# Weight-first opening, gates from unnormalised rows, and a flat expert loop in a graph and mixture-of-experts kernel

## The chip, the cores and the metric

The kernel runs on one core of a Trainium2 chip. The metric is device time in microseconds (us) of one execution. A core has a tensor engine (TensorE, PE), a vector engine (VectorE, DVE), a scalar engine (ScalarE, ACT), GpSimd (POOL) and a sync engine (SyncE, SP) that here only issues DMAs. Each runs its own program in order; semaphores tie them together.

## The reference

`x` is 2048 x 512 float32, `adj` 2048 x 2048. A quantised graph layer and a top-1 mixture of 8 experts, each added to its input:

```python
def _layernorm(x): return (x - mean(x)) / sqrt(var(x) + 1e-5)

# graph layer, on layernorm(x)
w_norm   = (weight - mean(weight)) / std(weight, ddof=1)
weight_q = _weight_quant(w_norm, wgt_alpha, 3)            # 7 levels each way
xq       = _act_quant(input, act_alpha, 4)                # 15 levels
support  = relu(matmul(xq / act_delta, weight_q / wgt_delta) * act_delta * wgt_delta)
output   = matmul(adj / asf, _act_quant(support, act_alpha2, 4) / support_delta) * asf * support_delta
x = x + output
# experts, on layernorm(x)
probs      = softmax(tokens @ gate_w)                     # 512 x 8
expert_idx = argmax(probs)
pos        = cumsum(one_hot(expert_idx)) - 1              # slot in the expert, CAP = 640
h          = relu(expert_input @ w1[e])                   # 512 x 2048
x          = x + probs[expert_idx] * (h @ w2[e])          # 2048 x 512
```

## The kernel before

Tokens are 16 tiles (`NT`) of 128 rows. Float32 products that need accuracy are made of two parts, `hi` (the rounded value, written by ScalarE) and `lo` (the rest, written by VectorE), so each product of two such operands takes three matmuls, and one with a matrix of small integers two.

**Opening.** SyncE issues, in this order, the scales, the gate matrix, the first four tiles of `x`, the weight, the other x tiles and four adjacency items (L274 to L281). VectorE takes the statistics of x tiles 0 to 3 (`tile_stats`, L638), then those of the weight (L668), the row scales (`row_scales`, L652), the weight's mean and deviation with two TensorE matmuls (L987), and codes the weight in three passes over 2,048 columns (L683 to L685). The loop over t (L687 on VectorE, L446 on ScalarE, L1011 on TensorE) then normalises and codes one tile of x (L695), transposes it (L1016), multiplies it by the weight (`support`, L991) and codes the result into `S`. The first three rows of the adjacency product are made inside this loop (`head_rows`).

**Adjacency product.** Twelve more tiles of output rows run in `group_b`, 32 matmuls each (`adj_rows`, L1055). After each tile VectorE's `post` (L724) forms `x1 = acc * k_out + x` (L728), its statistics, the reciprocal root (`rsqrt`, with ScalarE's `sd_rows`) and the normalised rows in `xn_ring` (L741). In the next tile, TensorE transposes these rows (`gate_in`), ScalarE copies them (`xn1T_copy`) and TensorE multiplies by the gate (`gate_out`). GpSimd writes x1 to `out_rows` and the normalised rows to `xn_rows` (`rows_dma`). While the last tiles run, the first expert items are loaded and split.

**Routing.** `choose` (L780) finds each token's expert, `choices` (L1102) counts the tokens ahead of it with matmuls, `assign_slots` (L794) turns that into a slot, and `tokens` (L1113) scatters token numbers to slots by a one-hot product. This is done for tiles 0 to 11 (`EARLY`) beside the last adjacency tiles: `choose` after `post(13)`, `choices` after tile 14, `assign_slots` after `post(14)`, `tokens` after tile 15; and for tiles 12 to 15 afterwards. Then follow the slot indices (L864), three products for the probabilities and their scatter (L867 to L869, L1139), and a table of passes (L874 to L901). GpSimd copies indices and gathers rows (L346), TensorE transposes them (`rows_turned`), ScalarE and VectorE write the halves into `xT`.

**Experts.** One pass handles up to 320 tokens (`HALF`) of an expert; here there are 8 passes. TensorE's outer loop runs over passes p, an inner one over 4 chunks j of 512 hidden columns (L1239 to L1261). A chunk exists in five widths (256, 272, 288, 304, 320 tokens), chosen by a tree of branches (`narrowest`, L1248), the narrowest first in the code. `between(p, j)` (L1204) stands behind the five and transposes finished outputs (`final`) and the next pass's gathered rows after chunks 0, 1 and 2. Other engines run ahead or behind by semaphores; GpSimd gathers for pass p + 2 and scatters results of pass p.

## Time and profile before

| | us |
|---|---|
| median of 3 runs | 673.39 (672.86 to 673.5) |
| profiled execution | 675.87, its span 674.3 |
| opening, to the first weight product | 0 to 22 |
| graph layer's first part | 22 to 67 |
| adjacency product | 67 to 193 |
| routing, to the first expert matmul | 193 to 219 |
| expert loop | 219 to 656 |
| last outputs | 656 to 674 |

TensorE is busy 89% of the span, VectorE 61%, ScalarE 44%, GpSimd 16%. Busy shares are averages over these stages. The chain of waits gives, for each stretch of time, the work that the end hung on; "issue" in it is time in which an engine waited for nothing that the profile shows. The granted clock is TensorE's, 1.00 being 2.4 GHz and 0.50 1.2 GHz.

### The profile page before, as it was taken

Reading aid. Unit: us, or ns where it says so; the run is one execution under the profiler, and the core shown is the slowest. Engines: PE = TensorE matmul, PEld = TensorE weight load, DVE = VectorE, ACT = ScalarE, POOL = GpSimd, SP = SyncE. Lnnn points to the kernel's source line nnn. Section 1 sums busy time; section 2 is a strip of 40 time slices with the busy share of each in tenths; the row PEclk is TensorE's granted clock in tenths of the full one; section 3 lists DMA queues with packets and bytes.
Section 4 is the critical chain, followed back from the end, with each engine's and each line's share of the span. In section 5 each row is a group of like instructions: output and inputs, shape, how many; then the busy total and the mean of one; then the engine's idle time right before and its main releaser. Section 6 shows DMA issues by size and latency. Waiting matters only on the chain.

```text
span 674.3 us, 13468 instructions
## 1 busy us (share of the span) xinstructions
PE 603.3 (89%) x4232; PEld 562.4 (83%) x4233; DVE 411.3 (61%) x842; ACT 296.9 (44%) x577; POOL 107.1 (16%) x148
## 2 busy tenths in 40 slices
PE   0699999999974899999999999989999999999991
PEld 0477778888864789999999999879999999989990
DVE  6897685666567445665666666546556666656531
ACT  1688363333220345544554544435454544544420
POOL 1000021111112301001400400400130140140021
PEclk9899989999985889999999999999999999999996
DMA  8504485445111534453553555533473375345110
GB/s 337 224 1 170 160 304 196 182 176 187 64 64 28 185 125 145 183 219 136 198 232 153 193 204 200 185 143 136 163 269 146 144 257 199 141 175 204 54 35 35
DMA packets 20311, 110.44 MB, mean 164 GB/s; under 512 B 4285, under 2 KB 4285, under 8 KB 9408
## 3 DMA queue, kind: packets, MB, share of 16 engines
q1 hardware_dynamic: 12528, 89.15, 34.4%
q0 software_dynamic: 7760, 20.99, 9.0%
q8 instruction: 14, 0.23, 0.2%
q14 instruction: 9, 0.07, 0.0%
HBM read 100.29 MB, written 13.63 MB: 169 GB/s over the span
## 4 chain that ended last, share of the span: by engine, by line
PE 82%; DVE 9%; issue 4%; ACT 2%; DMA 1%; POOL 0%; SPq 0%; DVEq 0%; ACTq 0%; POOLq 0%
PE row_acc L1167 30%; PE y_acc L1178 29%; PE row_acc L1058 12%; PE tp L1157 2%; PE y_acc L1005 2%; PE tp L1149 2%; PE y_acc L1052 2%; DVE bn L643 1%; PE row_acc L995 1%; PE tp L1042 1%; ACT hi L432 1%; DVE lo L591 1%; DMA x<-x_rows 1%; PE row_acc L1139 1%; PE tp L1016 1%
## 5 line engine op out<-in xcount | busy, mean ns | idle before, releaser
L1167 PE MATMUL row_acc<-S,hi 128*128 x1024 | 203.1, 295 | 12.7 <-issue 12.1
L1178 PE MATMUL y_acc<-fr,hi 128*128 128x256 f32 (+3 forms) x1024 | 196.3, 288 | 0.0
L1167 PEld LDWEIGHTS row_acc<-S,hi 128*128 128x128 f32 x1024 | 164.7, 193 | 19.4 <-issue 19.1
L747 DVE TENSOR_TENSOR lo<-raw,hi 128x512 fp32r<-128x512 f32 x256 | 165.5, 688 | 2.7
L1178 PEld LDWEIGHTS y_acc<-fr,hi 128*128 128x128 f32 x1024 | 161.0, 190 | 0.0
L1167 PE MATMUL row_acc<-S,lo 128*128 x512 | 148.8, 291 | 0.0
L1178 PE MATMUL y_acc<-fr,lo 128*128 128x256 f32 (+3 forms) x512 | 147.1, 287 | 0.0
L489 ACT ACTIVATE hi<-raw 128x512 fp32r<-128x512 f32 x256 | 146.3, 623 | 0.0
L965 DVE SCALAR_TENSOR_TENSOR fr<-row_acc,fr 128x320 fp32r<-128x320 f32 x128 | 62.7, 490 | 121.4 <-ACT fr L568 121.4
L568 ACT ACTIVATE fr<-row_acc 128x320 fp32r<-128x320 f32 x128 | 56.1, 438 | 158.5 <-PE row_acc L1167 157.8
L1167 PEld LDWEIGHTS row_acc<-S,lo 128*128 128x128 f32 x512 | 98.9, 193 | 0.0
L1178 PEld LDWEIGHTS y_acc<-fr,lo 128*128 128x128 f32 x512 | 97.2, 190 | 0.0
L1058 PE MATMUL row_acc<-S,hi 128*128 128x512 f32 x208 | 84.8, 408 | 0.0
L1058 PE MATMUL row_acc<-S,lo 128*128 128x512 f32 x208 | 82.4, 396 | 0.0
L401 POOL DMA_INDIRECT out_rows<-fb,idx_s x24 | 23.7, 986 | 287.9 <-DVE fb L929 287.3
L591 DVE SCALAR_TENSOR_TENSOR lo<-raw,con,hi 128x512 fp32r<-128x512 f32 x64 | 44.6, 746 | 7.3 <-ACT hi L432 7.1
L536 ACT ACTIVATE S<-tp 128x512 f32 (+3 forms) x27 | 14.2, 527 | 78.2 <-PE tp L1149 78.2
L1058 PEld LDWEIGHTS row_acc<-S,hi 128*128 128x128 f32 x208 | 39.7, 191 | 7.9
L1058 PEld LDWEIGHTS row_acc<-S,lo 128*128 128x128 f32 x208 | 39.7, 191 | 7.8
L432 ACT ACTIVATE hi<-raw,con 128x512 fp32r<-128x512 f32 x64 | 42.0, 712 | 5.6 <-PE y_acc L1005 5.5
L916 DVE TENSOR_TENSOR S<-tp,S 128x512 f32 (+3 forms) x27 | 16.3, 603 | 34.4 <-ACT S L536 34.4
L929 DVE SCALAR_TENSOR_TENSOR fb<-tp,p_s,fb 128x512 f32<-128x512 f32 (+1 forms) x24 | 17.8, 745 | 19.8 <-PE tp L1157 19.7
(168 smaller groups left out, 501.1 us busy)
## 6 DMA issues: line engine op xcount, KB each, us to landing
raw<-experts SPq DMA_DIRECT2D x64, 1024.0 KB, 5.2
raw<-adj_tiles SPq DMA_DIRECT2D x16, 1024.0 KB, 5.1
x<-x_rows SPq DMA_DIRECT2D x4, 1024.0 KB, 9.9
out_rows<-x POOLq DMA_DIRECT2D x16, 256.0 KB, 2.4
xn_rows<-fb POOLq DMA_DIRECT2D x16, 256.0 KB, 2.3
fb<-gnn_weight SPq DMA_DIRECT2D x1, 1024.0 KB, 6.9
fb<-xn_rows,idx_g POOLq DMA_INDIRECT x27, 3.4
fb<-out_rows,idx_s POOLq DMA_INDIRECT x24, 4.3
```

What stands on the lines that cost most here:

```text
L401: nc.gpsimd.indirect_dma_start(out=out[:, :], out_offset=bass.IndirectOffsetOnAxis(ap=idx_s[0:n, c:c + 1], axis=0), in_=xres[0:n, c, :], i ...
L432: nc.scalar.activation(piece(hi, slot, j), piece(raw, slot, j), ACT.Copy if scale is None else ACT.Identity, scale=1.0 if scale is None el ...
L489: nc.scalar.activation(piece(hi, slot, j), piece(raw, item % RING, j), ACT.Copy).then_inc(hi_ready, 1)
L568: nc.scalar.activation(h_hi[:, s % 2, :], row_acc[s % 2][:, 0:HALF], ACT.Relu) \
L591: v.scalar_tensor_tensor(out=piece(lo, slot, j), in0=a, scalar=scale, in1=b, op0=ALU.mult, op1=ALU.subtract).then_inc(lo_ready, 1)
L747: v.tensor_tensor(piece(lo, slot, j), piece(raw, item % RING, j), piece(hi, slot, j).bitcast(F32), ALU.subtract).then_inc(lo_ready, 1)
L916: v.tensor_tensor(x_lo, tp[(c + 1) % 2][:, 0:KD * n].rearrange("p (k n) -> p k n", k=KD), x_hi.bitcast(F32), ALU.subtract).then_inc(xt_lo, 1)
L929: v.scalar_tensor_tensor(out=xres[0:n, c, :], in0=tp[c % 2][0:n, :], scalar=p_s[0:n, c:c + 1], in1=xres[0:n, c, :], op0=ALU.mult, op1=ALU. ...
L965: v.scalar_tensor_tensor(out=h_lo[:, s % 2, :], in0=row_acc[s % 2][:, 0:HALF], scalar=0.0, in1=h_hi[:, s % 2, :].bitcast(F32), op0=ALU.max ...
L1058: last = mm(row_acc[j % 2][:], part[:, j, jt * P:(jt + 1) * P], S[:, jt, :], start=(jt == 0 and part is hi), stop=(jt == NT - 1 and part i ...
L1167: last = mm(row_acc[i % 2][:, 0:w], a[:, 0, at:at + P], b(k, w), start=(k == 0 and m == 0), stop=(k == KD - 1 and m == 2))
L1178: last = mm(y_acc[k][:, 0:w], a[:, 1, at:at + P], b[:, i % 2, 0:w], start=False, stop=False, skip_group_check=True)
```

## The change

**Opening.** The weight is loaded in two halves ahead of x, the first x group in two halves, the gate after them. VectorE takes the weight's statistics first and puts the x statistics between the steps of the weight's mean and deviation; the row scales follow the weight's scale. VectorE codes three quarters of the weight, the last two passes after the first x tile's codes; GpSimd codes the last quarter. In the loop the statistics of tiles 4 to 7 move to t = 1 and 2.

**Routing.** The gate matrix has its column means taken off, so that gates can be taken from x1: `gate_in` transposes x1 (now in `x1_ring`; the normalised rows go to `x`), the choice is made on unnormalised logits, and the differences are multiplied by the reciprocal deviation (`rs_all`) before the exponential. The tiles are three parts, 0 to 11, 12 to 14, and 15. Part 1 is chosen and assigned before `post(13)`, part 2 before `post(15)`; TensorE's side of both lies inside tiles 13 and 15. Part 3 has its own short code (`choose_last`, `assign_last`). The slot index is formed by one operation (empty slots decode to 2T), and the first gather reads it without a copy. Probabilities are no longer scattered by a product: they are transposed, written to `prob_rows` and fetched by an indirect DMA per segment, three more a pass.

**Expert loop.** TensorE has one loop over 32 chunks. The transposes stand at its head (`turned_between`), the widths run from the widest down, and a chunk waits for its operand itself.

```diff
@@ sync @@
             sp.dma_start(scal[:], scal_in).then_inc(small_in, 16)
-            sp.dma_start(gate[:], gate_in).then_inc(small_in, 16)
-            for g in range(4):
+            for k in range(0, KD, 2):
+                sp.dma_start(wraw[:, k:k + 2, :], w_in[:, k:k + 2, :]).then_inc(w_in_sem[k // 2], 16)
+            for t in range(0, STEP_A, 2):
+                sp.dma_start(x[:, t:t + 2, :], x_in[:, t:t + 2, :]).then_inc(x_first[t // 2], 16)
+            sp.dma_start(gate[:], gate_in).then_inc(gate_here, 16)
+            for g in range(1, 4):
...
@@ gpsimd @@
+            pool.wait_ge(w_scaled, 1)
+            last_k = KD - 1
+            ch.then(nc.gpsimd.tensor_scalar(wraw[:, last_k, :], wraw[:, last_k, :], w_mean, w_scale, ALU.subtract,
+                                            ALU.mult))
+            ch.then(nc.gpsimd.tensor_scalar(wraw[:, last_k, :], wraw[:, last_k, :], WGT_N, -WGT_N, ALU.min, ALU.max))
+            nc.gpsimd.tensor_scalar(wq[:, last_k, :], wraw[:, last_k, :], MAGIC, MAGIC, ALU.add, ALU.subtract) \
+                .then_inc(wq_ready, 1)
...
-            nc.gpsimd.tensor_copy(idx_g[:], slot_idx[:, 0:NSEG]).then_inc(staged, 1)
-            pool.wait_ge(staged, 1)
             for c, n in enumerate(SLOT_TILES):
-                gather_dma(c, n)
+                gather_dma(c, n, slot_idx)
...
+                for c, n in enumerate(SLOT_TILES):
+                    nc.gpsimd.indirect_dma_start(
+                        out=p_s[0:n, c:c + 1], out_offset=None, in_=prob_rows[:, :],
...
@@ vector, opening @@
-            for j in range(STEP_A):
-                tile_stats(j)
...
             dve.sem_inc(w_stat_ready, 1)
-            row_scales(0)
+            tile_stats(0)
+            tile_stats(1)
...
+            tile_stats(2)
+            tile_stats(3)
+            dve.wait_ge(sd_ready, 1)
             ch.then(v.reciprocal(w_scale, w_dev[:]))
             ch.then(v.tensor_tensor(w_scale, w_scale, k_w, ALU.mult))
...
+            dve.sem_inc(w_scaled, 1)
+            row_scales(0)
+
+            wide = slice(0, KD - 1)
+            ch.then(v.tensor_scalar(wraw[:, wide, :], wraw[:, wide, :], w_mean, w_scale, ALU.subtract, ALU.mult))
...
+                if t == 0:
+                    weight_codes()
...
@@ vector, group_b @@
+                    if last and j == 1:
+                        choose(PARTS[0], 1)
+                        assign_slots(PARTS[0], 1)
+                    if last and j == 3:
+                        choose(PARTS[1], 2)
+                        assign_slots(PARTS[1], 2)
                     post(t, row_acc[j % 2], j, g)
-                    if last and j == 1:
-                        choose(slice(0, EARLY), 1)
-                    if last and j == 2:
-                        assign_slots(slice(0, EARLY), 1)
...
@@ vector, after the last tile @@
+            choose_last(NT - 1)
+            assign_last(NT - 1)
 
             dve.wait_ge(tok_done, 1)
...
+            v.tensor_scalar(slot_idx[:], tok_ps, -1.0, 2.0 * T, ALU.mult, ALU.add).then_inc(idx_ready, 1)
...
@@ tensor @@
-                pe.wait_ge(xn1_ready, step)
+                pe.wait_ge(x1_ready, step)
...
+            def tile_and_choices(t, j):
+
+                adj_rows(t, j, range(9), False)
+                gate_in(t, (j - 1) % 2, (j - 1) % RING)
+                adj_rows(t, j, range(9, 13), False)
+                choices(PARTS[0], 1)
+                adj_rows(t, j, range(13, NT), True)
+                gate_out(t)
+
+            def last_tile(t, j):
+
+                adj_rows(t, j, range(2), False)
+                gate_in(t, (j - 1) % 2, (j - 1) % RING)
+                adj_rows(t, j, range(2, 6), False)
+                gate_out(t)
+                adj_rows(t, j, range(6, 10), False)
+                choices(PARTS[1], 2)
+                tokens(PARTS[0], 1)
+                adj_rows(t, j, range(10, NT), True)
...
+            choices_before_last(NT - 1)
             gate_in(NT, 1, RING - 1)
+            tokens(PARTS[1], 2)
             gate_out(NT)
...
+            with pe.Fori(0, n_pass * NC) as qc:
+                p, j = qc // NC, qc % NC
+                turned_between(p, j)
+                n_tok = pe.snap(tokens)
...
+                    mid = (a + b + 1) // 2
+                    with pe.If(n_tok > WIDTHS[mid - 1]):
+                        widest(mid, b)
+                    with pe.Else():
+                        widest(a, mid - 1)
+                    pe.nop()
+
+                widest(0, len(WIDTHS) - 1)
```

## Rows read from the trace of the kernel before

**Rows 1.** The page: the span, and the chain's shares by engine.

```profile
span 674.3 us, 13468 instructions
...
PE 82%; DVE 9%; issue 4%; ACT 2%; DMA 1%; POOL 0%; SPq 0%; DVEq 0%; ACTq 0%; POOLq 0%
```

**Rows 2.** Windows by stage: TensorE, weight load, VectorE, ScalarE, GpSimd busy, clock, DMA.

```profile
0.00:22.00 22.00, 2.62 (x10) 2.09 (x12) 15.25 (x51) 3.95 (x7) 3.68 (x16) 1.00 0.88 357
22.00:67.00 45.00, 40.98 (x191) 32.49 (x190) 37.81 (x98) 38.10 (x62) 0.00 (x0) 0.96 0.24 96
...
200.00:219.00 19.00, 8.63 (x67) 7.80 (x67) 13.24 (x53) 1.89 (x4) 4.77 (x6) 0.50 0.09 25
219.00:233.00 14.00, 13.87 (x100) 13.62 (x100) 7.15 (x12) 5.91 (x12) 6.07 (x8) 0.84 0.65 222
233.00:239.00 6.00, 1.79 (x8) 1.42 (x8) 0.00 (x0) 0.03 (x1) 0.00 (x0) 0.85 0.01 3
239.00:656.00 417.00, 404.39 (x3186) 395.95 (x3187) 248.68 (x426) 197.98 (x405) 72.11 (x84) 0.99 0.45 171
```

**Rows 3.** The chain, opening: start us, us, what.

```profile
1.90 4.79 DMA x<-x_rows
```

**Rows 4.** The page's DMA issues: KB each, median us to landing.

```profile
fb<-gnn_weight SPq DMA_DIRECT2D x1, 1024.0 KB, 6.9
fb<-xn_rows,idx_g POOLq DMA_INDIRECT x27, 3.4
```

**Rows 5.** Timeline, opening: start us, us, engine, line, operation.

```profile
6.71 2.48 DVE L643 BATCH_NORM_STATS2 bn<-x 128x6 f32<-128x512 f32 x4 [1.16 <-DMA x<-x_rows]
...
12.50 0.18 DVE L597 RECIPROCAL aff<-sd 128x4 f32<-128x4 f32 x1 [0.25 <-DVE mv_w L670]
...
15.78 1.35 DVE L683 TENSOR_SCALAR fb<-fb,con 128x2048 f32<-128x2048 f32 x1
...
19.71 1.59 POOL L343 MEMSET fb<- 128x1536 f32 x1 [16.66 <-DVE fr L685]
...
21.10 0.48 DVE L695 TENSOR_SCALAR fb<-fb 128x512 f32<-128x512 f32 x1
```

**Rows 6.** Timeline, routing, same columns.

```profile
187.52 0.25 DVE L800 TENSOR_TENSOR key<-y_acc,mask 128x96 f32<-128x96 f32 x1
...
192.85 0.74 DVE L728 SCALAR_TENSOR_TENSOR x<-row_acc,con,x 128x512 f32<-128x512 f32 x1
...
200.44 0.19 DVE L784 TENSOR_REDUCE small<-y_acc 128x4 f32<-128x32 f32 x1 [3.77 <-PE y_acc L1052]
...
207.07 0.21 DVE L864 SCALAR_TENSOR_TENSOR slot_idx<-y_acc,empty 128x48 int32<-128x48 f32 x1
...
209.10 1.09 POOL L346 DMA_INDIRECT fb<-xn_rows,idx_g  x1 [0.92 <-POOL idx_g L369]
...
213.63 1.95 PE L1149 MATMUL tp<-ident,fb 128*128 128x128 f32 x8
...
213.87 0.20 DVE L901 CAST tab_i<-tab 128x64 int32<-128x64 f32 x1
...
217.34 0.42 DVE L916 TENSOR_TENSOR S<-tp,S 128x256 fp32r<-128x256 f32 x1 [0.41 <-ACT S L536]
...
218.87 0.79 PE L1167 MATMUL row_acc<-S,hi 128*128 x2 [1.98 <-issue]
```

**Rows 7.** The chain, expert loop: start us, us, what.

```profile
232.87 4.12 issue
...
252.36 0.30 issue
...
277.46 1.04 issue
...
448.17 2.15 issue
...
598.32 1.43 issue
```

280 lines of the change are left out of this document (167 added, 113 removed).

## The prediction

> **What bounds the kernel now.** I read the page first. The chain that ended last is 82% TensorE, and 4% of it is "issue", time in which TensorE waits for nothing that the profile shows [rows 1]. A table by stage then tells where TensorE is not the bound [rows 2]. In the first 22 us it works 2.6 us; in 200 to 219 us it works 8.6 of 19 us, with a granted clock of 0.50; in 233 to 239 us it works 1.8 of 6 us although no other engine does anything. From 22 to 67 us it is busy 41 of 45 us, and in the expert loop 404 of 417 us. So only three things can be won: the opening, the routing gap, and the gaps inside the loop. What is saved ahead of a TensorE-bound stretch arrives at the end whole. The profiled execution took 675.87 us (span 674.3), 2.48 us above the median 673.39 of the runs; I sum differences on the trace and take them from the median.
>
> **Opening.** The chain starts with the first megabyte of x, issued at 1.90 and landed after 4.79 us [rows 3]; the weight was issued at 2.36 and landed 6.9 us later, at 9.26 [rows 4]. That is 2.57 us a megabyte behind a latency of 4.79 - 2.57 = 2.2 us. VectorE takes x's four statistics (2.48 us, 0.62 each), then the weight's, the row scales from 12.50 on, and the three weight passes from 15.78; the second tile's codes come at 21.10 and end at 21.58 [rows 5]. From there TensorE goes on without an opening debt.
> After the change the weight's halves are issued at about 1.42 and 1.9 and land at 4.9 and 6.2, x's at 7.5 and 8.8. VectorE: weight statistics 4.9 to 7.4, aggregate to 7.8, x tiles 0 and 1 to 9.05 (TensorE's mean runs below), three small operations to 9.65, x tiles 2 and 3 and their aggregates to 11.3 (the second mean and ScalarE's root, about 0.9, below), weight scale to 11.7, row scales 1.25 (12.50 to 13.75 before) to 12.95, the first pass over three quarters of the weight 0.75 x 1.35 = 1.0 to 14.0, first codes 0.42 to 14.4, two passes 0.93 each to 16.3, second codes to 16.7. So 21.6 becomes 16.7; rounded down for the small gaps, **-4.8 us**. The moved tile statistics (t = 4, 5 no longer ahead of the second codes) stay inside the three steps before the next row scales. GpSimd takes the last quarter from 11.7: the nearest row is its memset of 1,536 columns, 1.59 us or 0.53 for 512 [rows 5]; three such passes are 1.6 us, and at twice that, since these also read, 3.2: done by 14.9, under VectorE's 16.3. Without that cover each late microsecond costs one. The 19 more memsets ahead of `consts` are of one to three columns and have until 7.8, when TensorE first needs `consts`. The gate's DMA now stands behind 2 MB and lands near 9; its four matmuls and the centring fall in idle time. The adjacency items are behind the same bytes as before: item 1 lands near 22.1 and is wanted near 23.0, a margin of about 1 us. Bounds: -5.5 to -3.
> The window before the weight passes shows no GpSimd work beside VectorE's. The Trainium skill (SBUF — State Buffer, Who interferes with whom) says that a VectorE instruction that uses its second port locks GpSimd out for its whole length. By it the quarter would wait for at most one 1.0 us pass and still be under cover; the sum stays.
>
> **Routing.** Before: x1 of the last tile at 192.85, normalised rows, transposes, gates, choice at 200.44, indices at 207.07, first gather at 209.10, then the probability matmuls and from 213.63 the turning of the gathered rows; the table is complete at 214.07, the last operand at 217.76, the first expert matmul at 218.87 [rows 6].
> The last adjacency tile ends *later* after the change. `assign_slots` for the first tiles took 187.52 to 192.9, 5.4 us, on VectorE [rows 6], and now stands ahead of `post(13)` while its positions come only three row blocks before that tile's end, so x1 of tile 13 comes 4 us later; ScalarE's `sd_rows(13)` then holds the expert pieces and the copy of tile 14's transposes, and I get two stalls of 0.7 us on TensorE. The gates of tile 15 (0.8), two choices (0.5 each) and the 12 token matmuls (1.5) now lie inside tile 15. x1 of the last tile starts at 196.4 instead of 192.85: +3.5. Behind it the gate path is shorter: the transposes read x1, but ScalarE's in-order queue has `sd_rows(15)` ahead of the copy, so the copy starts at x1 + 2.25, gates done at x1 + 4 to 5, against 7.55 before. Choice starts at 200.4 to 201.2: nothing won so far.
> From the choice on: four operations of one tile 0.85, one prefix matmul 0.3, seven short operations 1.35, one token matmul 0.35, one index operation 0.3, so indices at 204.0 against 207.3. The gather's index copy goes; I take half of the 1.8 us from the indices (207.28) to the gather, so first gather near 204.9 against 209.10. With 3.4 us to land [rows 4] the rows are there at 208.3; the table came 6.8 us behind the indices, of which 2.9 were the probability products that go, so with two new operations (0.5) it is ready at 208.5, and TensorE now reads it first, 208.8. Turning the rows and splitting them (213.63 to 217.76, 4.1 us), with some 0.5 for the wait on the second gather, gives the last first-pass operand at 213.4 instead of 217.8. The one probability transpose lies inside. **-4.4 us** on the operand.
>
> **Expert loop.** Three terms. (a) The first jump out of the 256-wide code to the turning code stalls 4.12 us, after 1.1 us of issue at the loop's entry (217.76 to 218.87) [rows 6, 7]. Afterwards the turning code is at the loop's head, and the widest code next to it; the 256-wide code is the far one. The same stall then falls at the entry, from about 212.6 on, beside the wait for the last operand: start near 217.2. Before, start plus stall was 218.87 + 4.12 = 222.99; of the 5.8 us, 4.4 are counted above, so **-1.4**. The clock was 0.84 and 0.85 in the two windows around these stalls [rows 2]; one slow episode instead of two saves about half of the 3 us of the second, **-1.3**. (b) Other first uses: width 288 stalled 2.15 us at 448 [rows 7] and 1.03 after it; 272 and 304 none. With far jumps forward I take one more such event, **+3.2**, bounds -3.2 to +6.4. (c) Between passes there is nothing to hide the control: gaps 1.04, 1.17, 0.67, 1.17, 0.64, 0.66, 1.43, together 6.8 us; inside a pass 0 to 0.34 follow the transposes (0.30 at 252.36) [rows 7], where the first and the last of the seven stand, and one of 24. The flat loop drops an inner exit, an outer jump, a semaphore pair and a register setup, and adds a quotient and a remainder; 0.35 of about 0.97 us, seven times, **-2.5**. In-pass the back jump moves ahead of the transposes; the sum of work is the same, I take 0, bounds -2 to +4 (24 times 0.15).
> The three extra probability gathers per pass (about 1.3 us each on GpSimd's queue) delay the next row gather by 3.9 us, in the second pass from 329 to 333, and with 3.4 us to land [rows 4] it is there at 336, wanted after the next chunk, at 343. If it were not, seven times up to 3.9 us.
> Sum: -4.8 - 4.4 - 1.4 - 1.3 + 3.2 - 2.5 = **-11.2 us**; 673.39 - 11.2 = 662.2.
>
> **Rivals.**
> 1. *Forecast*, 662.2. For it: TensorE is full behind each of the places.
> 2. *The gate path gives nothing and the code fetches are dearer*: every width stalls at first use (+3.2 more), the loop's control gives nothing (+2.5): 667.9. For it: three fetches of code surround the 448 us stall; against: 272 and 304 passed free. Added: 662.2 + 5.7.
> 3. *Fetches hidden*: no stall of a new width, control down by 0.7 each: 673.39 - 11.9 - 3.2 - 4.9 = 653.4.
> 4. *Slower: the fetch stall recurs in every turn.* A chunk of 256 now needs the head and the far end of the loop. If one of them must be fetched again each time, each of the 31 turns after the first costs 2.15 us, +66.6, less the 14.4 us of gains (4.8 + 4.4 + 1.4 + 1.3 + 2.5): 673.39 + 52.2 = 725.6. It decides once 7 turns stall (14.4 / 2.15). Against: before, head and turning code were as far apart, and from 252 to 433 no turn shows over 1.2 us. The Trainium skill (Runtime: NRT & Kernel Launch, Instruction fetch mechanics) says that a taken branch whose target lies outside the prefetched window must wait for a fetch. By that rule the kernel before would stall each turn; the trace contradicts it here except at first uses.
> 5. *The change doesn't do what it says in the routing*: ScalarE's order (`sd_rows` ahead of the copy) and late tiles 13 and 14, with stalls that bring the clock down for a few us, cost 4 more: 666.2.
>
> **How the numbers follow.** Forecast 0.58, rival 2 0.12, rival 3 0.08, rival 4 0.08, rival 5 0.12, the rest 0.02 near no change. 1, 2, 5 and part of 3 lie within 654.5 to 669. Bounds added the bad way (opening -3, widths +6.4) meet its top. Within 0.2% (1.35 us, about what can be measured here) 0.02; faster 0.90; slower 0.08.
>
> **What would show it.** Second codes at 16.7, GpSimd's quarter done before 16.3; stalls of TensorE in tiles 14 and 15 and x1 of the last tile about 1.3 us earlier than 192.85 on the new clock; indices at about 199.2, first expert matmul at 212 to 213; no 4 us gap behind the first chunk; gaps at pass ends of 0.3 to 0.8 us. Wrong it is if a late adjacency item or the GpSimd quarter holds the opening, or if gaps of 2 us stand at the head of chunks.

## The result, and the profile after

The changed kernel takes 668.64 us (median of 4 runs, 667.73 to 669.34) against 673.44 for the kernel before in the same comparison: ratio 0.9919, 95% interval 0.9897 to 0.994. That is 4.8 us, of the 11.2 that were forecast. The profiled execution took 668.80 us, its span is 667.2, so the spans differ by more than the medians, 7.1 us: the profiled execution of the kernel before was 2.4 us above its median.

The page of the kernel after: span, the queue that fetches instructions (packets, MB, share), the chain by engine, the group of up products (the matmuls with `w1`) that holds the loop's gaps (busy, mean ns, then idle time just before them).

```profile
span 667.2 us, 13600 instructions
...
q8 instruction: 12, 0.20, 0.1%
...
PE 84%; DVE 6%; issue 5%; ACT 2%; DMA 1%; POOL 0%; SPq 0%; DVEq 0%; POOLq 0%; ACTq 0%
...
L1279 PE MATMUL row_acc<-S,hi 128*128 x1024 | 200.5, 292 | 21.3 <-issue 21.3
```

The queue and the same group on the page of the kernel before:

```profile
q8 instruction: 14, 0.23, 0.2%
...
L1167 PE MATMUL row_acc<-S,hi 128*128 x1024 | 203.1, 295 | 12.7 <-issue 12.1
```

VectorE's share of the chain fell from 9% to 6% [rows 1]: 4 us less in the opening, 6 us less behind the last adjacency tile, and the rest in stretches where TensorE has work as well; "issue" rose from 4% to 5%, and TensorE's own idle time ahead of the up products rose by 8.6 us. The windows by stage of the kernel after (columns as in [rows 2]) say where:

```profile
0.00:20.00 20.00, 4.51 (x19) 3.98 (x21) 15.38 (x50) 4.66 (x7) 8.88 (x38) 1.00 0.88 340
20.00:67.00 47.00, 43.67 (x200) 34.55 (x199) 40.07 (x103) 39.18 (x63) 0.72 (x1) 0.96 0.31 125
...
201.00:211.00 10.00, 3.00 (x13) 2.16 (x13) 6.46 (x31) 1.89 (x4) 3.27 (x4) 0.50 0.16 46
211.00:220.00 9.00, 0.00 (x0) 0.00 (x0) 0.01 (x1) 0.00 (x0) 4.20 (x6) 0.50 0.25 62
220.00:224.00 4.00, 3.94 (x22) 3.94 (x23) 0.49 (x1) 0.98 (x3) 3.08 (x4) 0.62 0.47 119
224.00:650.00 426.00, 413.59 (x3277) 404.16 (x3275) 255.60 (x439) 203.40 (x417) 96.09 (x101) 1.00 0.46 173
```

From 211 to 220 us no engine but GpSimd does anything, and GpSimd's work is wanted only a pass later. The last operand of the expert loop is ready at 210.83 where it was at 217.76, and the first expert matmul comes at 220.06 where it was at 218.87 [rows 6]. What opening and routing won is spent there. The queue that fetches instructions moves 5 of its 12 packets between 211 and 225 us and none in the 440 us behind, though 31 turns of the loop still run. In the kernel before, 4 of 14 packets come between 222 and 238 us, two of them where the 4.12 us gap begins, and the last 3 between 439 and 451 us, around the 2.15 us one [rows 7]. So the long gaps are where code is being fetched; what they then depend on is for the experiments.

The opening of the kernel after (timeline; columns as in [rows 5]):

```profile
5.71 2.57 DVE L702 BATCH_NORM_STATS2 bn_w<-fb 128x6 f32<-128x512 f32 x4 [1.42 <-DMA fb<-gnn_weight]
...
12.82 2.09 POOL L366 TENSOR_SCALAR fb<-fb,con 128x512 f32<-128x512 f32 x1 [9.14 <-DVEq L719]
...
14.39 1.33 DVE L723 TENSOR_SCALAR fb<-fb,con 128x1536 f32<-128x1536 f32 x1
...
16.27 1.99 POOL L369 TENSOR_SCALAR fr<-fb 128x512 fp32r<-128x512 f32 x1
...
16.39 1.36 DVE L727 TENSOR_SCALAR fb<-fb 128x1536 f32<-128x1536 f32 x1
...
17.78 1.30 DVE L728 TENSOR_SCALAR fr<-fb 128x1536 fp32r<-128x1536 f32 x1
...
19.00 0.41 DVE L739 TENSOR_SCALAR fb<-fb 128x512 f32<-128x512 f32 x1
```

The second tile's codes begin at 19.00 instead of 21.10 [rows 5] and end at 19.41, where the forecast had their end at 16.7. The routing (timeline):

```profile
193.88 0.75 DVE L777 SCALAR_TENSOR_TENSOR fb<-row_acc,con,x 128x512 f32<-128x512 f32 x1 [1.28 <-PE row_acc L1143]
...
201.02 0.21 DVE L945 TENSOR_SCALAR slot_idx<-y_acc 128x48 int32<-128x48 f32 x1 [0.50 <-PE y_acc L1233]
...
202.21 1.11 POOL L376 DMA_INDIRECT fb<-xn_rows,slot_idx  x1 [3.35 <-DVE slot_idx L945]
...
205.31 0.20 DVE L979 CAST tab_i<-tab 128x64 int32<-128x64 f32 x1
...
210.40 0.42 DVE L993 TENSOR_TENSOR S<-tp,S 128x256 fp32r<-128x256 f32 x1 [0.41 <-ACT S L570]
...
220.06 0.79 PE L1279 MATMUL row_acc<-S,hi 128*128 x2 [9.55 <-issue]
```

The last tile's x1 is 1.03 us later on the clock of the span, the indices are 6.05 and the first gather 6.89 us earlier [rows 6]: the part of the routing that stood behind the last tile is 7 to 8 us shorter. In the loop (chain: start, us, what):

```profile
210.83 9.23 issue
...
247.11 0.37 issue
...
272.32 0.74 issue
```

The 4.12 us behind the first chunk and the 2.15 us at the first use of width 288 [rows 7] are gone, and so is the slow clock that followed each; 9.23 us at the entry have come. The gaps at the seven pass boundaries (0.74 the first) sum to 4.87 us, 6.78 before. Behind the transposes there are 24 gaps with 6.9 us in all (0.37 is one of them), before 16 with 3.9.

### The profile page after: what moved, and what is told of

It reads as the page before. It is cut to its first block, busy times and chain, and to the rows that moved or that the text cites. A ratio compares the mean times of both kernels' runs of the same rounds, so it can differ in the third digit from the quotient of the medians.

```text
span 667.2 us, 13600 instructions
## 1 busy us (share of the span) xinstructions
PE 598.7 (90%) x4240; PEld 556.4 (83%) x4241; DVE 412.1 (62%) x866; ACT 296.9 (44%) x577; POOL 136.8 (21%) x186
## 4 chain that ended last, share of the span: by engine, by line
PE 84%; DVE 6%; issue 5%; ACT 2%; DMA 1%; POOL 0%; SPq 0%; DVEq 0%; POOLq 0%; ACTq 0%
PE row_acc L1279 30%; PE y_acc L1290 29%; PE row_acc L1143 13%; PE y_acc L1090 2%; PE y_acc L1137 2%; PE tp L1269 2%; PE tp L1261 2%; PE row_acc L1080 2%; ACT hi L466 1%; DMA x<-x_rows 1%; DVE bn L679 1%; PE tp L1127 1%; DVE lo L625 1%; PE tp L1101 1%; DMA fb<-xn_rows,slot_idx 1%
## 5 line engine op out<-in xcount | busy, mean ns | idle before, releaser
L1279 PE MATMUL row_acc<-S,hi 128*128 x1024 | 200.5, 292 | 21.3 <-issue 21.3
L1290 PE MATMUL y_acc<-fr,hi 128*128 128x256 f32 (+3 forms) x1024 | 196.4, 288 | 0.0
L1279 PEld LDWEIGHTS row_acc<-S,hi 128*128 128x128 f32 x1024 | 162.4, 191 | 28.7 <-issue 28.7
L1143 PEld LDWEIGHTS row_acc<-S,hi 128*128 128x128 f32 x208 | 39.7, 191 | 7.8
L993 DVE TENSOR_TENSOR S<-tp,S 128x512 f32 (+3 forms) x27 | 16.3, 603 | 30.7 <-ACT S L570 30.7
L385 POOL DMA_DIRECT2D out_rows<-fb x16 | 8.9, 557 | 124.6 <-DVE fb L777 67.7
```

The lines of the kernel that those rows point to most:

```text
L993: v.tensor_tensor(x_lo, tp[(c + 1) % 2][:, 0:KD * n].rearrange("p (k n) -> p k n", k=KD), x_hi.bitcast(F32), ALU.subtract).then_inc(xt_lo, 1)
L1143: last = mm(row_acc[j % 2][:], part[:, j, jt * P:(jt + 1) * P], S[:, jt, :], start=(jt == 0 and part is hi), stop=(jt == NT - 1 and part i ...
L1279: last = mm(row_acc[i % 2][:, 0:w], a[:, 0, at:at + P], b(k, w), start=(k == 0 and m == 0), stop=(k == KD - 1 and m == 2))
L1290: last = mm(y_acc[k][:, 0:w], a[:, 1, at:at + P], b[:, i % 2, 0:w], start=False, stop=False, skip_group_check=True)
```

## The experiments

One measure makes the traces comparable: the entry, where the chain's last evicted operand of the first pass is ready, splits each span into what lies ahead of the expert loop and what is left, the loop with its entry gap and the last outputs. It takes out the differences of up to 2.4 us that arise ahead of the loop from the clock (last section). Each trace is one execution. The ratio is to the kernel before in the same comparison, where its median was 673.0 to 675.2 us, so medians of different comparisons differ by up to 2 us without a cause in the kernel.

| kernel | entry | span less entry | median us | ratio to before (95%) |
|---|---|---|---|---|
| before | 217.78 | 456.5 | 673.44 | 1 |
| changed | 210.83 | 456.4 | 668.64 | 0.9919 (0.9897 to 0.994) |
| opening_only | 213.56 | 456.3 | 672.36 | 0.997 (0.9954 to 0.9987) |
| old_loop | 210.86 | 456.0 | 668.87 | 0.9913 (0.9891 to 0.9935) |
| new_loop_only | 216.20 | 456.8 | 675.18 | 1.0014 (0.9998 to 1.0031) |
| dve_weight | 208.89 | 457.5 | 667.58 | 0.9889 (0.9867 to 0.9911) |
| narrow_first | 210.95 | 460.4 | 673.25 | 0.9991 (0.9973 to 1.0008) |
| chain_wide | 211.92 | 459.2 | 672.6 | 0.9994 (0.9962 to 1.0026) |
| chain_narrow | 210.36 | 460.2 | 672.63 | 0.9976 (0.9956 to 0.9995) |

### One part at a time

**opening_only**: the kernel before with the new opening, nothing else. **old_loop**: the changed kernel with the expert loop of before. **new_loop_only**: the kernel before with the flat loop.

```diff
@@ old_loop, tensor engine @@
-            with pe.Fori(0, n_pass * NC) as qc:
-                p, j = qc // NC, qc % NC
-                turned_between(p, j)
+            with pe.Fori(0, n_pass) as p:
...
+                with pe.Fori(0, NC) as j:
...
+                    narrowest(0, len(WIDTHS) - 1)
+                    between(p, j)
```

> The kernel before with the new opening alone. In the trace of the changed kernel the second x tile's codes end at 19.4 us against 21.6, and the first weight product starts 2.3 us earlier. Theory A (the opening gives 2.3 us and the stretch behind it keeps them): 673.4 - 2.3 = 671.1 us, first weight product near 20.2 us. Rival B (the prediction's 4.8 us are there but are hidden by something else of the change): 668.6 us. Rival C (given back before 96 us by slower steps of the loop over tiles): 673.4 us.

> The changed kernel with the expert loop of before (two nested loops, the turning behind the widths, narrowest first); opening and routing as changed. Theory A (the flat loop pays 9.2 us at its entry and gets 8.3 us back in its turns, against 1.1 us at the entry before): a first expert matmul near 212 us, a stall of about 4 us after the first chunk, in all within 1 us of the changed kernel's 668.6. Rival B (the flat loop is worth the 2.5 to 5 us of the prediction and the routing gave time back): 671 to 673 us.

> The kernel before with the flat expert loop alone, widest first. Theory A: an entry stall of 9 us in place of 1.1, no 4 us stall after the first chunk and none at the first use of 288; in all 673.4 + 1 = 673 to 674.5 us. Rival B (the entry stall of the changed kernel comes from its routing, which sends TensorE's sequencer there too early, not from the loop's code): entry about 1 us, and 666 to 668 us.

The opening is worth 0.3%, 2.0 us by the ratio. From opening_only to old_loop the ratio falls by 0.0057, 3.8 us: the routing, which was not run alone. The flat loop is worth nothing: with the loop of before put back the time stays (668.87 beside 668.64); alone the flat loop gives 1.0014, with an entry gap of 9.59 us. That shows that its entry gap does not come from the new routing. The product of old_loop and new_loop_only, 0.9927, agrees with the change's 0.9919: the parts add. The gain that was forecast for the loop is missing, and a part of that for the opening.

### The opening: who codes the weight, and the transfers

**dve_weight**: VectorE codes all four quarters. **one_dma**: the weight in one transfer and the first x group in one.

```diff
@@ dve_weight @@
-            ch.then(nc.gpsimd.tensor_scalar(wraw[:, last_k, :], wraw[:, last_k, :], w_mean, w_scale, ALU.subtract,
...
-            wide = slice(0, KD - 1)
+            wide = slice(0, KD)
@@ one_dma @@
-            for k in range(0, KD, 2):
-                sp.dma_start(wraw[:, k:k + 2, :], w_in[:, k:k + 2, :]).then_inc(w_in_sem[k // 2], 16)
+            sp.dma_start(wraw, w_in).then_inc(w_in_sem[0], 16)
```

> The changed kernel with the whole weight coded by VectorE, nothing by GpSimd. In the changed kernel VectorE's three passes over three quarters took 1.33, 1.36 and 1.30 us, as long as over four quarters before (1.35, 1.23, 1.23), while GpSimd's three took 2.09, 1.19 and 1.99. Theory A (the two engines hold each other up, so the quarter saves nothing): passes of 1.35, 1.23, 1.23 again, and 668.0 to 668.6 us. Rival B (the quarter saves VectorE its share, and the passes are long for another reason, as the DMAs that run beside them): each pass 0.3 to 0.4 us longer still, 669.8 us.

> The changed kernel with the weight in one DMA and the first four x tiles in one, same order. In the changed kernel the weight's second half was there only when VectorE was done with the first, and the DMAs moved 115 to 200 GB/s between 2.2 and 4.5 us, against 418 from 5 us on. Theory A (halving the transfers slows their start): the whole weight lands by 6.2 us, its statistics run 6.2 to 8.7, second codes within 0.5 us of 19.0. Theory B (the rate at the start is the same whatever the size): the weight lands at 7 us or later, statistics to 9.5, everything behind it about 1 us later, second codes near 20.

The timeline of dve_weight:

```profile
14.18 1.34 DVE L713 TENSOR_SCALAR fb<-fb,con 128x2048 f32<-128x2048 f32 x1
...
15.90 1.22 DVE L717 TENSOR_SCALAR fb<-fb 128x2048 f32<-128x2048 f32 x1
17.15 1.23 DVE L718 TENSOR_SCALAR fr<-fb 128x2048 fp32r<-128x2048 f32 x1
18.30 0.42 DVE L729 TENSOR_SCALAR fb<-fb 128x512 f32<-128x512 f32 x1
```

Alone, VectorE passes over the whole weight in 1.34, 1.22 and 1.23 us; beside GpSimd it took 1.33, 1.36 and 1.30 for three quarters of it, and GpSimd 2.09, 1.19 and 1.99 for one quarter. The split saves nothing and costs 0.7 us (19.00 to 18.30). VectorE's short operations pay as well: the first tile's codes took 0.71 us beside GpSimd and 0.43 without it, one of the row scales 0.49 and 0.17. In the medians the gain of dve_weight is not clear of noise (0.9889 and 0.9919, the intervals overlap). The Trainium skill (SBUF — State Buffer, Who interferes with whom) says that VectorE, when it uses its second port, and GpSimd share one pair of ports: whichever issues first holds it for its whole instruction, and the other is blocked. The traces agree in both directions, as far as each engine's operations are longer beside the other's.

Timeline of one_dma:

```profile
6.80 2.47 DVE L700 BATCH_NORM_STATS2 bn_w<-fb 128x6 f32<-128x512 f32 x4 [2.31 <-DMA fb<-gnn_weight]
...
20.00 0.41 DVE L737 TENSOR_SCALAR fb<-fb 128x512 f32<-128x512 f32 x1
```

In one piece the weight's statistics begin at 6.80 instead of 5.71 and the second codes come 1.0 us later. So the halves pay 1 us there. That the statistics still begin 0.8 us behind the forecast's 4.9 goes with the rate of the first transfers: the changed kernel's DMA moves 168 GB/s between 2.2 and 4.5 us, and 418 GB/s from 5 to 6 us. With a single execution its time, 668.37 us, decides nothing; that trace has none of the slow stretches ahead of the loop (last section), so its entry, 210.01, is no later than the changed kernel's.

### The order of the widths

**narrow_first**: the flat loop with the narrowest width first in code. **chain_wide**, **chain_narrow**: comparisons one after the other instead of a tree, from the widest or from the narrowest.

```diff
@@ narrow_first @@
-                    mid = (a + b + 1) // 2
-                    with pe.If(n_tok > WIDTHS[mid - 1]):
-                        widest(mid, b)
+                    mid = (a + b - 1) // 2
+                    with pe.If(n_tok <= WIDTHS[mid]):
+                        narrowest(a, mid)
@@ chain_wide @@
-                    mid = (a + b + 1) // 2
+                    mid = a + 1
```

> The changed kernel with the widths from the narrowest up again; the turning stays at the loop's head, the loop stays flat. Theory A (the 9.2 us at the loop's entry are waits for code, because the way to the 256-wide code jumps over the four wider ones): entry 1 to 1.5 us, and a stall of about 4 us moves behind the first chunk, where the loop's end is the far place; 668.6 - 8 + 4 = 664 to 665 us. Rival B (the stall is the flat loop's register work or the wait on the third operand): entry unchanged at 9 us, 668.6 us.

> The changed kernel with the same order of widths, but all four comparisons at the loop's head, so that one jump leads to any width, where the tree has a second comparison beside the 288-wide code's end and jumps from there to the 256-wide code. Theory A1 (the 9.2 us are two fetches one after the other, one for the second comparison, one for the chunk): entry 4.5 to 5.5 us, 664 to 665 us. Theory A2 (one fetch with a second block, whatever the number of jumps): 9 us, 668.6 us. Narrow turns lose 0.1 to 0.2 us each to more comparisons or gain as much by fewer; the sum over 31 turns stays within 3 us.

> The changed kernel with a chain of comparisons, the narrowest first: one comparison and no jump to the 256-wide code. Theory A: entry 1 to 1.5 us, a 4 us stall behind the first chunk, and the gaps of the 256-wide turns (0.23 to 0.43 us behind the transposes) shorter by one comparison than in the tree; 663.5 to 665 us. Rival C (the gaps come from the jump back and the quotient, not from the comparisons): same gaps as in the changed kernel.

Chain of narrow_first:

```profile
210.95 1.52 issue
...
226.16 7.69 issue
```

Chain of chain_wide:

```profile
211.92 5.99 issue
...
320.00 3.99 issue
...
325.26 1.25 issue
```

None is faster than the changed kernel; by the ratios they are 3.8 to 5.0 us slower (chain_wide's executions spread from 669.33 to 678.75 us). No theory had any of them above 668.6 us. The entry alone came out as forecast for narrow_first and chain_narrow, and near it for chain_wide (5.99 where 4.5 to 5.5 was expected of a single jump). The long gaps sum to 9.2 us in narrow_first (1.52 + 7.69), 11.2 in chain_wide, 10.7 in chain_narrow (1.39 at the entry, 4.80 behind the first chunk, 4.46 at the first use of 288), against 9.2 in the changed kernel and 8.4 in the kernel before (1.09 + 4.12 + 2.15 + 1.03 behind it). The order decides when TensorE waits, and no order that was tried does away with it. Comparisons by themselves are not what the entry waits for: with two of them narrow_first enters in 1.52 us, with one chain_narrow in 1.39, where the code of the used width stands first. In the changed kernel all of it falls where the clock is at its lower level already; a gap inside the loop brings the clock down once more. With narrow_first the mean clock is 0.75 in the 6.2 us behind the 7.69. All its gaps sum to 22.5 us against 21.0, and that clock costs 1.5 more (0.25 of 6.15 us of work): 3.0 of the 4.0 us by which it is longer from the entry on; the last one is not accounted for.

### Going through the loop once while TensorE is idle

**warm**: dve_weight with one turn more, made ahead of the entry transposes, in which the chunk is jumped over.

```diff
+            with pe.Fori(0, 2) as w:
+                with pe.If(w > 0):
+                    into_loop()
+                    pe.reg_mov(turns, n_pass * NC)
...
+                with pe.Fori(0, n_turns) as qc:
...
+                                with pe.If(w > 0):
+                                    chunk(p, j, qc, WIDTHS[a], x_part(0), x_part(1))
```

> The version in which VectorE codes the whole weight (667.58 us), with one turn more of TensorE's flat loop, made before the gathered rows land (about 201 to 205 us in that version's own time), in which no matmul runs: the selection goes down to the narrowest version and out again, and the entry transposes and all real turns come after it in the same code. Theory 1 (the waits for code are paid at first visits of far code, about 9 us in all whatever the order): the visits of the empty turn fall into idle time, the 9.23 us entry gap shrinks to 1 to 5 us (the chunk's own code, which the empty turn jumps over, may still have to come), the first expert matmul moves from 218 us to 210 to 214, median 659 to 664 us. Theory 2 (the entry gap is the cost of selecting out of the loop each time it is entered, or of blocks that do not stay): gap again about 9 us, median 667 to 669, or longer by the empty turn if that one delays the transposes.

It takes 691.68 us (ratio 1.0242, 1.0226 to 1.0259). Its chain:

```profile
202.42 3.44 DMA fb<-xn_rows,slot_idx
205.87 14.12 issue
...
224.15 2.48 issue
```

The rows are there at 205.87, but the empty turn holds TensorE until 219.99, and 2.48 us of gap still follow. Five packets of instructions come in that time, at 208.5, 209, 213.5, 216.5 and 220 us. The empty turn alone cost more than the entry does. Both ranges were missed by more than 20 us; the gap did shrink from 9.23 to 2.48, as theory 1 has it, but about 4 us of idle time had been there to hide a wait of some 18, and the delayed transposes are the risk that theory 2 named. The entry came 15.3 us later than in dve_weight. The loop behind its gap is 16.3 us longer too, as each turn now has further comparisons (with `w`): the gaps behind the transposes sum to 13.4 us instead of 6.7, those at pass boundaries to 8.1 instead of 4.9. So warm shows what going through the code costs in idle time; it is no clean test of the loop behind it.

### The number of copies

A copy is the chunk's code for one width. **one_width**: the changed kernel with one width. **five_same**: five copies, all of 304 tokens; the comparisons and the length of the code stay, one copy is ever executed. Both compute 304 columns in every pass. **w3_flat**, **w4_flat**: dve_weight with three and four widths. **old_loop_dve**, **w4_old**, **w3_old**, **w3_full**: dve_weight with the nested loop of before and five, four and three widths. **before_w3**: the kernel before with three widths.

```diff
-WIDTHS = list(range(256, HALF + 1, 16))
+WIDTHS = [304]
@@ five_same @@
+WIDTHS = [304] * 5
@@ w3_flat, w3_old @@
+WIDTHS = [256, 272, 304]
@@ w4_flat, w4_old @@
+WIDTHS = [256, 272, 304, HALF]
@@ w3_full, before_w3 @@
+WIDTHS = [256, 272, HALF]
```

> The changed kernel with a single chunk width of 304 tokens in place of the choice of five: the loop body holds one copy of the chunk instead of five, and every chunk computes 304 columns where 256 to 304 are needed, so that the passes take longer (by the rows, 301 ns a matmul instead of 284 to 295). Theory 1 (waits are for far code at first visit): entry gap of 1 to 3 us instead of 9.23, no gap over 2 us anywhere in the loop, total of gaps outside the transposes at most 8 us. Theory 2 (the entry gap is for something else, such as the register load or the evicted operands): entry gap stays near 9 us.

> The changed kernel with five copies of the chunk, all of 304 tokens: the selection's comparisons and the length of the loop's code are those of the changed kernel, but one copy alone is ever executed, and the matmuls are those of the kernel with one copy (span 678.2 us, no gap in the loop over 1 us). Theory A (gaps are paid for the selection's jumps over other copies, each turn): gaps behind the transposes of 5 to 7 us in all and at pass boundaries 4 to 6 us, entry about 9 us, span 694 to 700 us. Theory B (gaps are paid at the first visit of a copy that is used, then little): entry 4 to 9 us, all others below 3 us together, span 682 to 690 us.

> The version in which VectorE codes the whole weight (667.58 us, flat loop) with three widths, 256, 272 and 304, in place of five: the passes here hold 256 tokens or less four times, 272 twice, 288 and 304 once each, so only the pass of 288 computes 16 columns more (384 matmuls x about 6 ns = 2.3 us). Theory A: less code to jump over, entry gap 4 to 7 us in place of 9.23, gaps behind transposes 3 to 5 us in place of 6.9, no first visit of a 288 copy; median 660 to 665 us. Theory B: only that first visit goes (it costs nothing here as it is), so gaps stay at about 9 and 6.9 us; median 668 to 671 us.

> The same flat loop with four widths, 256, 272, 304 and 320: one copy fewer than the changed kernel, one more than w3_flat. Theory A (the gaps grow with the copies): between w3_flat and the version with five, entry gap 6 to 9 us, median 1 to 3 us above w3_flat. Theory B: as w3_flat within 1 us, 668 to 671 us.

> The changed kernel with VectorE coding the whole weight and with the expert loop of before: opening and routing of the change, no flat loop. If the parts add (flat loop worth nothing, whole weight on VectorE worth 1 us), the median is 667 to 668 us, beside 667.58 for the same with the flat loop and 668.87 with the quarter on GpSimd; entry gap about 1.1 us and 4.1 us after the first chunk, 2.2 and 1.0 us in the later pass of 288 tokens. If the flat loop does bring something beside this opening, it is above 669.

> The version with the opening and routing of the change, the whole weight on VectorE and the nested loop of before, with four widths 256, 272, 304 and 320. Beside w3_old (656.26 us, three copies) and old_loop_dve (668.51 us, five copies). Theory A (waits grow with the copies in this loop too): 659 to 665 us, gap behind the first chunk 3 to 4.5 us, boundaries and transposes between those of the two. Theory B (what w3_old gained was the visit of the 288 copy alone): within 1 us of w3_old.

> The same three widths in the loop of before (nested, narrowest first), with the opening and routing of the change and the whole weight on VectorE (668.51 us with five widths). Both theories: the 288 copy's first visit (2.2 + 1.0 us) goes, 2.3 us of columns come. Theory A: the gap behind the first chunk falls from 4.1 us and the pass boundaries from about 7 us to 5; median 662 to 667 us. Theory B: only the above, 667 to 669 us. If the flat form matters with few copies, w3_flat is more than 2 us below this one.

> The same with three widths 256, 272 and 320: it covers every size that an expert's half can have. Beside w3_old it computes 16 columns more in the passes of 288 and 304 tokens: 2 x 384 matmuls x about 6 ns = 4.6 us. Both theories of the waits say 656.3 + 4.6 = 661 us, range 659.5 to 662.5; below 658 us would say that columns are cheaper than the rows say.

> The kernel before with the widths 256, 272 and 320 in place of five, nothing else changed. If the parts add, it gains what w3_full gains on old_loop_dve (668.51 us), 7 to 8 us: 665.5 to 668 us beside 674.5. If few copies pay only with the new opening or routing, it is above 670 us.

| kernel | copies, loop | entry | entry gap | span less entry | median us | ratio to before (95%) |
|---|---|---|---|---|---|---|
| one_width | 1, flat | 210.08 | 0.96 | 468.1 | 679.8 (one) | |
| five_same | 5, flat | 209.76 | 8.96 | 483.4 | 694.81 (one) | |
| w3_flat | 3, flat | 208.37 | 6.04 | 449.5 | 660.67 | 0.9813 (0.9789 to 0.9838) |
| w4_flat | 4, flat | 208.76 | 6.55 + 0.97 | 455.7 | 666.66 | 0.9894 (0.9874 to 0.9914) |
| dve_weight | 5, flat | 208.89 | 9.23 | 457.5 | 667.58 | 0.9889 (0.9867 to 0.9911) |
| w3_old | 3, nested | 207.84 | 0.99 | 445.8 | 656.26 | 0.9744 (0.9724 to 0.9765) |
| w3_full | 3, nested | 210.25 | 0.97 | 451.6 | 664.87 | 0.9869 (0.9843 to 0.9894) |
| w4_old | 4, nested | 210.12 | 1.14 | 452.4 | 663.99 | 0.9851 (0.9824 to 0.9878) |
| old_loop_dve | 5, nested | 208.42 | 1.10 | 458.9 | 668.51 | 0.9902 (0.988 to 0.9924) |
| before_w3 | 3, nested | 218.27 | 0.97 | 451.4 | 670.42 | 0.9949 (0.9932 to 0.9967) |

The page and the chain of one_width:

```profile
q8 instruction: 9, 0.15, 0.1%
...
L1279 PE MATMUL row_acc<-S,hi 128*128 x1024 | 218.2, 304 | 1.3 <-DVE S L993 1.3
```

```profile
210.08 0.96 issue
...
283.27 0.44 PE tp L1261 x4
283.71 3.31 PE row_acc L1279 x24
```

The chain of five_same:

```profile
209.76 8.96 issue
...
276.84 0.31 issue
277.15 3.57 PE row_acc L1279 x24
...
291.73 3.58 PE row_acc L1279 x24
```

With one copy the 21.3 us of idle time ahead of the up products are 1.3: the loop's jumps, its quotient and remainder, the waits and the transposes cost TensorE nothing that shows. With five copies of which one is ever used, the entry gap is 8.96 us. So the entry gap is the price of reaching code behind copies that are never executed, and not of those copies' own first use. Besides, each later turn is longer: 0.31 us at each pass boundary, and 3.33 to 3.58 us for the first 24 matmuls where one copy takes 3.31. From the entry on 15.3 us lie between the two kernels, whose matmuls are the same: 8.0 at the entry, 2.2 at the boundaries, and 5.8 in the first matmuls of the 31 later turns, 0.19 us each; the first turn's take 5.11 us against 5.80, with a mean clock of 0.89 in the 10 us from 220 on in the one and 0.70 from 210 on in the other. Whether the 0.19 is for the comparisons or for the distance no run shows; no packet of instructions comes then. Theory A had the entry right and the gaps behind the transposes (5 to 7 us) wrong, which are 0.1 us in all. In the flat loop the instruction queue's packets follow the copies: 9 with one, 10 with three, 11 with four, 12 with five (0.20 MB for 12, some 17 KB each), of which 7 come ahead of the loop each time. The nested loop has 10 and 11 with three and four copies but 14 with five, the last three around the first use of 288.

In the flat loop the entry gap goes 0.96, 6.04, 7.52 and 9.23 us with 1, 3, 4 and 5 copies (7.52 is 6.55 and 0.97 four matmuls later). The nested loop pays its first jump behind the first chunk instead: 2.91 us in w3_old with three copies (1.97 and 2.35 in w3_full and before_w3), 4.31 with four, 3.75 and then 0.95 in old_loop_dve with five (4.13 in old_loop). The fourth copy, w4 against w3, costs 6.2 us from the entry on in the flat loop and 6.6 in the nested one, with the same matmuls. Expected were 1 to 3 us for the flat loop, and 662 to 667 us for w3_old, which takes 656.26: both missed low on what a copy costs. Chain of w3_old:

```profile
207.84 0.99 issue
...
222.84 2.91 issue
```

With three widths the nested loop is the better one (445.8 against 449.5 from the entry on, 4.4 us in the medians), with four too (452.4 against 455.7), with five they are equal in median (668.51 and 667.58, the intervals overlap). Only with five does the nested loop meet a first visit in the middle of the loop, with a lower clock behind it. Windows of old_loop_dve and then of w3_old, the pass of 288 tokens:

```profile
440.00:452.00 12.00, 9.18 (x49) 8.73 (x48) 4.33 (x8) 3.55 (x7) 1.03 (x1) 0.72 0.14 36
```

```profile
440.00:452.00 12.00, 12.00 (x91) 12.00 (x90) 6.34 (x11) 5.03 (x10) 1.00 (x1) 1.00 0.45 183
```

The flat loop bought protection against that visit, and taking one copy out of the code buys it for less. w3_old beats both kernels, by 2.6% and 1.8% (656.26 against 673.96 and 668.64; it covers sizes to 304 tokens, as in this input). w4_old and w3_full cover every size, and are not to be told apart (0.9851 and 0.9869, intervals overlap); each is at least 0.5% below the changed kernel. w3_full is 8.6 us above w3_old where 4.6 were expected: both wide passes go from 304 to 320 columns, and by the chain 12 up products take 1.76 us instead of 1.65, so 2 x 384 / 12 x 0.11 = 7.0; 2.4 more lie ahead of the loop (entry 210.25 against 207.84), and its first stall is 0.94 shorter. before_w3 gains 0.5%, 3.4 us, and w3_full on old_loop_dve 0.3% by the ratios; 7 to 8 were expected of both. The price of a column accounts for 2.4 of what is missing. The two gains are not to be told apart within their intervals, so nothing speaks against adding the parts.

## Why the prediction was wrong, point by point

Two steps failed. The opening priced VectorE's passes over three quarters of the weight by their columns, though GpSimd works beside them, and gave 2.1 us instead of 4.8. The loop was to give 2.0 us (-1.4 - 1.3 + 3.2 - 2.5) by one known stall moved to the entry, one more first use, and cheaper boundaries, and gave nothing: its entry gap is 9.23 us, as it grows with copies that are not executed. Of the 6.4 us between forecast and measurement some 2.6 are the opening's, 1.7 the loop's, and 2.3 come from the traced execution that was taken as the start (below); the routing gave 0.2 more than forecast.

**The opening, forecast -4.8, is -2.1 on the trace** (21.10 to 19.00; -2.0 by the ratio of opening_only). Two steps failed. "The weight's halves ... land at 4.9" took a latency and a rate from one megabyte; the statistics began at 5.71; the first transfers run at 168 GB/s, less than half the rate behind them. And "the first pass over three quarters of the weight 0.75 x 1.35 = 1.0" with two of 0.93: they took 1.33, 1.36 and 1.30, 1.1 us more together, since GpSimd works beside them; the first codes and a row scale add 0.6 for the same reason. GpSimd's own passes were put at 0.53 to 1.07 and took 1.19 to 2.09. The prediction had used the rule of the Trainium skill (SBUF — State Buffer, Who interferes with whom) in one direction only, GpSimd waiting for VectorE; by that rule whichever issues second waits. The cover that hid them is gone with it: GpSimd's part ended at 18.26, not before 16.3. That no row of before shows GpSimd beside VectorE was noted and then not priced; -2.1 lies outside the bounds of -5.5 to -3.

**The routing, forecast -4.4, is right**: the last operand came 6.93 us earlier, of which 2.3 are the opening (first weight product 22.59 to 20.23), so -4.6; 3.8 by the ratios. On the clock of before (2.3 us added) its steps are close: x1 of the last tile at 196.2 (forecast 196.4), indices at 203.3 (204.0), first gather at 204.5 (204.9), last operand at 213.1 (213.4). Not so the "two stalls of 0.7 us" in the late tiles, which are 0.3 us together. The items listed for the shift of x1 (0.8 + 1.0 + 1.5, and the two stalls) come to 4.7 us where 3.5 was taken, and 3.3 was measured: near it because two errors cancel.

**Loop, term (a), forecast -1.4 and -1.3 of clock.** The step "the same stall then falls at the entry, from about 212.6 on, beside the wait for the last operand" failed: it did fall at the entry, but 9.23 us of it and beside nothing, from 210.83 on. Start plus stall was 222.99 before and is 220.06: -2.9, where opening and routing alone had brought 6.9. So +4.0 in place of -1.4. The size was taken from the one jump behind the first chunk (4.12 us, between copy 256 and the turning code), which passes four copies too; the entry of the flat loop, whose used copy is last, reaches over the same number, as in five_same, and takes more than twice as long. With one jump in place of the tree's two it takes 5.99 (chain_wide), so part of the difference lies in the number of jumps; the rest is open. The clock's part is -3.2 rather than -1.3: from the entry on, what is work on the chain sums to 420.8 us before and 417.6 after. Two slow stretches of before fell away, behind the 4.12 us and behind the stall of 288 ((1 - mean clock) x busy time, 1.6 and 1.5 us), and the first chunk lost 0.7; the first matmuls of the later turns are a little longer.

**Term (b), forecast +3.2, is -3.2**: no width stalled at first use; the stall of 288 (2.15 + 1.03) is gone too. The first visits had become part of the entry gap. (a) and (b) together, without the clock: forecast +1.8, measured +0.8. The mechanism of term (b) was wrong even where the sum is near.

**Term (c), forecast -2.5 and 0 inside a pass**: boundaries -1.9 (6.78 to 4.87). Inside a pass "the sum of work is the same, I take 0, bounds -2 to +4" failed; it came out at the upper bound, +4.0: 6.9 us behind the transposes against 2.9 (3.9 less the 1.03 of the 288 visit). Before, the transposes stood between the chunk and the jump, and their 1 us may have covered the jump; now comparisons and jumps over the copies follow the transposes. That this placement is the cause is argued; shown is that the gaps vanish with one copy.

The sum on the trace: -2.3 - 4.6 + 4.0 - 3.2 + 4.0 - 1.9 - 3.2 = -7.2, of 7.1 measured between the spans. The medians are only 4.8 apart, since the traced execution of the kernel before was 2.4 us above its median. The prediction saw that and still took differences on the trace from the median; these 2.3 us of the miss are no term of its sum.

**The rivals.** 2 priced dearer fetches at +5.7 and hit the size (667.9 against 668.64) by luck: it had one more width stalling by itself, which none did, and the loop's control giving nothing. 3 fell: with five copies nothing was hidden. 4 fell in its size, no turn stalled by 2.15 us; yet 0.2 to 0.4 us do recur in most turns. The Trainium skill (Runtime: NRT & Kernel Launch, Instruction fetch mechanics) says that a taken branch outside the prefetched window waits for a fetch: at first visits the traces agree, with packets of the instruction queue beside the gaps (5 from 211 to 225 us); in the later turns of the changed kernel the same jumps are taken and no packet comes. 5 fell: the routing does what it says.

## What to carry to other kernels

A variant that is never executed costs about as much at the entry as one that is (8.96 and 9.23 us): count the copies that the sequencer must jump over, and price a new loop's entry by their number where the used copy stands last (here 1 to 9 us for 1 to 5), not by the one stall that the old trace shows. Reordering such code moves the waits, fewer copies remove them; a tile size that spares some matmul columns (16 columns of one pass, 2 to 3.5 us) has to earn its copy (the fourth, 6.2 to 6.6 us here). A share of work given to GpSimd beside VectorE is to be priced by a row where both run, and where none exists, at a loss.

## What the runs showed of the hardware

None of these figures is in the prediction.

- The gap at a loop's entry grows with code that is not executed, 0.96 to 9.23 us. Going through that code in an idle stretch took 14 us and more, so idle time ahead of the loop does not bring it in faster. Once the first of the code's packets are there, the rest follow 3 to 4.5 us apart, at the entry of the changed kernel (212.5, 217, 220 and 224 us) as in the empty turn of warm (209, 213.5, 216.5 and 220 us).
- VectorE passes over 1,536 columns beside GpSimd's take as long as, or longer than, passes over 2,048 columns alone (1.30 to 1.36 against 1.22 to 1.34 us).
- The clock ahead of the loop differs between traces whose tensor work there is the same. Windows 20 to 40 us of the changed kernel and then of w3_old: PE, PEld, DVE, ACT, POOL busy, then the clock.

```profile
20.00:40.00 20.00, 16.91 (x68) 12.70 (x67) 17.80 (x51) 16.46 (x27) 0.72 (x1) 0.91 0.32 134
```

```profile
20.00:40.00 20.00, 15.76 (x75) 11.85 (x74) 17.85 (x52) 17.50 (x30) 0.00 (x0) 1.00 0.33 135
```

In the one, two stretches, behind 30 and behind 90 us, run partly at the lower level of 1.2 GHz (mean clock 0.91 from 20 to 40 and 0.89 from 88 to 104 us), in the other none. Between w3_full and w3_old, which share all code ahead of the loop, the same difference goes with an entry 2.4 us later, and the kernel before and new_loop_only, which share it too, differ in the same way (0.91 and 0.89 against 1.00 and 1.00). Each trace is a single execution, and 23 executions of the kernel before in one comparison spread from 672.16 to 676.78 us with mean clocks from 0.970 to 0.958. Whether the slow stretches belong to a kernel or to an execution, and what brings them, stays open; comparisons of loops were made from the entry on for that reason.
